# Halving all expert weights in a fixed order ahead of the first tile of a mixture-of-experts kernel

## What was changed

- All eight experts are halved in the order of their numbers, at constant addresses: experts 0 and 1 in lead step 4, experts 2 to 7 in lead step 5. The first tile waits for all 24 pieces. The order table, the table of positions and the register loads of addresses are gone.
- The first table of tiles is made in lead step 4 from the counts of three groups (5 tiles), further ones after groups 6 and 12 (up to tiles 17 and 41), and the last after group 16. Before, they were made from 4 groups (9 tiles), 8 groups (25 tiles) and 16.
- The buffer of rows to scatter has three places instead of two.
- The loads of the third and fourth pair of experts are issued one step earlier, as are the sums of squares of the weights.
- In the lead steps the turned rows go to PSUM banks 5 and 6, the graph products to banks 2 and 3 alone, and the order of the work of ScalarE and TensorE within a step is another.

```diff
-    ROUTED = LEAD - 1
-    EARLY = ROUTED * PER_GROUP - (E - 1)
-    COUNTED = 8
-    MID = COUNTED * PER_GROUP - (E - 1)
+    COUNTED = (3, 6, 12)
+    ENDS = tuple(c * PER_GROUP - (E - 1) for c in COUNTED)
+    EARLY, MID = ENDS[0], ENDS[-1]
+    ROWS = 3
...
-        rows = sb("rows", [P, 2, G, ROW], F32)
+        rows = sb("rows", [P, ROWS, G, ROW], F32)
...
+        def turn_bank(n, half):
+            return bank[LEAD_TURN[half] if n < LEAD else half]
+        def rows_free(engine, n):
+            if n >= ROWS:
+                engine.wait_ge(scattered[n % ROWS], 16 * TOP * G * (n // ROWS))
...
             load_ahead(3, 1)
+            load_weights(2)
...
-                if n + 2 < PAIRS:
-                    load_weights(n + 2)
+                if n == 0:
+                    load_weights(3)
...
-            def high_weights(q, pieces):
-                for piece in pieces:
-                    k, j = q * PAIR + piece // 3, piece % 3
-                    if piece == 0 and q == 0:
-                        act.wait_ge(scale_ready, 1)
-                        act.wait_ge(order_ready, 1)
+            def high_weights(k):
+                if k == 0:
+                    act.wait_ge(scale_ready, 1)
+                to, source = k * 2 * SLOT, (k + FREE) * SLOT
+                for j in range(3):
                     if k >= FREE:
                         act.wait_ge(w_low, (k - FREE) * 3 + j + 1)
-                    to = act.value_load(cut_to[0:1, k:k + 1], min_val=0, max_val=(E + FREE - 1) * 2 * SLOT)
-                    source = act.value_load(cut_from[0:1, k:k + 1], min_val=FREE * SLOT, max_val=(E + FREE - 1) * SLOT)
...
             def lead_step(n, par):                      # ScalarE
+                cutting = n == PAIRS
+                root(n + 1, 0, stats1_ready, std1_ready)
+                take_z(n, 2)
+                if cutting:
                     act.wait_ge(norm_ready, 1)
                     nc.scalar.activation(norm[:, 2:3], norm[:, 1:2], ACT.Sqrt).then_inc(root_ready, 1)
...
                 take_z(n, 3)
+                if cutting:
+                    high_weights(0)
+                normalise1(n + 1, 1 - par)
+                take_z(n + 1, 0)
+                take_z(n + 1, 1)
                 if not is_first(n):
                     take_rows(n - 1, 0)
+                if cutting:
+                    high_weights(1)
                 root(n, 1, stats2_ready, std2_ready)
...
                 normalise2(n, par)
+                high_parts(n, par)
+            def last_lead_step(n, par):
+                take_z(n, 2)
+                high_weights(2)
+                take_z(n, 3)
+                high_weights(3)
+                take_rows(n - 1, 0)
+                root(n + 1, 0, stats1_ready, std1_ready)
+                normalise1(n + 1, 1 - par)
+                high_weights(4)
+                root(n, 1, stats2_ready, std2_ready)
+                normalise2(n, par)
+                for k in range(5, E):
+                    high_weights(k)
...
             def step(n, par, kind):                     # ScalarE
-                    if cut_beside(n):
-                        high_weights(cut_beside(n), (2, 3))
...
-                    if cut_beside(n):
-                        high_weights(cut_beside(n), (4, 5))
...
-                    if cut_behind(n):
-                        high_weights(cut_behind(n), (0, 1))
...
-                table.link(nc.vector.tensor_tensor(past_coef[:, 0:n, :], past[:, 0:n, :],
-                                                   next_at[:, :].unsqueeze(1).to_broadcast([P, n, E]), ALU.mult))
-                table.link(nc.vector.tensor_reduce(tile_tmp[:, 4, 0:n], past_coef[:, 0:n, :], AX_X, ALU.add))
-                nc.vector.tensor_scalar(tile_weights[:, c0:c1], tile_tmp[:, 4, 0:n], lies_at[:, 0:1], None, ALU.add
-                                        ).then_inc(tiles_ready, 1)
+                nc.vector.tensor_scalar(tile_weights[:, c0:c1], tile_expert[:, c0:c1], float(E - 1),
+                                        float(2 * SLOT), ALU.min, ALU.mult).then_inc(tiles_ready, 1)
...
             def early_table():
                 table.link(nc.vector.memset(first[:, :], 0.0))
-                counted(1, SUM, 0)
-                cut_order()
-                lying()
+                counted(1, 0)
                 shared_out(EARLY, whole)
...
             def last_lead_step(n, par):                 # VectorE
-                largest()
                 route(n - 2, par)
-                scales()
+                residual(n, par, range(0, 2))
+                low_weights(2)
                 places(n - 2, par)
-                early_table()
-                residual(n, par, range(0, 2))
-                low_weights(0, (0, 1))
                 statistics1(n + 1, 1 - par)
                 residual(n, par, range(2, G))
                 take_rows(n - 1)
-                low_weights(0, (2, 3))
+                low_weights(3)
                 inverse(n + 1, 0, std1_ready, norm1_ready)
-                low_weights(0, (4, 5))
+                low_weights(4)
                 inverse(n, 1, std2_ready, norm2_ready)
+                for k in range(5, E):
+                    low_weights(k)
...
-                if is_first(i, EARLY):
-                    pe.wait_ge(w_low, 3 * min(i + 1, E))
+                if is_first(i):
+                    pe.wait_ge(w_low, 3 * E)
```

More of the change, by code:

```diff
@@ L80, in build @@
     INTERLEAVED = PER_STEP * (NG - LEAD)
-    assert ROUTED % 2 == 0 and COUNTED % 2 == 0 and PER_STEP * (COUNTED - LEAD) < EARLY - 2
-    assert EARLY < INTERLEAVED < MID - 2 and (NT - MID) % 2 == 0
-    assert PER_STEP == PAIR and EARLY >= E
+    assert all(PER_STEP * (c - LEAD) + 1 < end for c, end in zip(COUNTED[1:], ENDS)) and COUNTED[0] < LEAD
+    assert INTERLEAVED < MID - 2 and (NT - MID) % 2 == 0
+    ROWS = 3
+    MOST = max(b - a for a, b in zip((0,) + ENDS, ENDS + (NT,)))
     X_SCALE = 2.0 ** 11
@@ L184, in build @@
         ends = sb("ends", [P, E], F32)
-        past = sb("past", [P, NTP, E], F32)
-        past_coef = sb("past_coef", [P, NTP, E], F32)
+        past = sb("past", [P, MOST, E], F32)
+        past_coef = sb("past_coef", [P, MOST, E], F32)
         tile_expert = sb("tile_expert", [P, NTP], F32)
[L188 to L198, removed]
+        tile_tmp = sb("tile_tmp", [P, 4, NTP], F32)
         expert_tmp = sb("expert_tmp", [P, 2, E], F32)
@@ L232, in build @@
         pads_stored = sem("pads_stored")
-        scattered = [sem(f"scattered{i}") for i in range(2)]
+        scattered = [sem(f"scattered{i}") for i in range(ROWS)]
         rows_loaded = [sem(f"rows_loaded{i}") for i in range(2)]
@@ L348, in x_landed, with scattered_rows @@
             return (x_loaded[n], 16) if n < 4 else (x_loaded[par], 16 * ((n - par) // 2))
[L350 to L356, removed]
+        def turn_bank(n, half):
+            return bank[LEAD_TURN[half] if n < LEAD else half]
+        def scattered_rows(engine, groups):
+            for r in range(ROWS):
+                engine.wait_ge(scattered[r], 16 * TOP * G * ((groups + ROWS - 1 - r) // ROWS))
+        def rows_free(engine, n):
+            if n >= ROWS:
+                engine.wait_ge(scattered[n % ROWS], 16 * TOP * G * (n // ROWS))
         def is_first(n, k=1):
@@ L367, in y_bank, with counts_at @@
             return bank[TURN if is_last(i) and c == 0 else DOWN[par]][:, c * D:(c + 1) * D]
-        def gnn_bank(n, t):
-            return bank[LEAD_GNN[t] if n <= LEAD else 2 + t % 2]
+        def counts_at(times):
+            return bank[ROUTER][:, D:D + E] if times == 1 else bank[TURN][:, 0:E]
         block = ctx.enter_context(nc.Block())
@@ L408, in _ @@
             load_ahead(3, 1)
+            load_weights(2)
             def load_tile(i, par):
[L412 to L416, removed]
+                if isinstance(i, int) and i in ENDS[:-1]:
+                    times = ENDS.index(i) + 1
+                    sp.wait_ge(tiles_ready, times + 1)
+                    scattered_rows(sp, COUNTED[times])
                 at = sp.value_load(tile_row[0:1, bass.ds(i, 1)], min_val=0, max_val=E * REGION)
@@ L449, in first_tiles @@
                 sp.wait_ge(tiles_ready, 1)
-                for par in range(2):
-                    sp.wait_ge(scattered[par], 16 * TOP * G * ((ROUTED + 1 - par) // 2))
+                scattered_rows(sp, COUNTED[0])
                 load_tile(0, 0)
                 load_tile(1, 1)
-            phase1_steps(step, first_tiles, lambda: None)
+            phase1_steps(step, first_tiles, lambda times: None)
             sp.wait_ge(pad_at_ready, 1)
@@ L466, in _ @@
             sp.wait_ge(blank_stored, 16)
-            for par in range(2):
-                sp.wait_ge(scattered[par], 16 * TOP * G * NG // 2)
-            sp.wait_ge(tiles_ready, 3)
+            scattered_rows(sp, NG)
+            sp.wait_ge(tiles_ready, len(ENDS) + 1)
             with sp.Fori(0, (NT - MID) // 2) as i:
@@ L597, in stored @@
```

(91 more changed lines are left out.)

125 lines of the change are left out of this document (34 added, 91 removed).

## The computation

```python
x = x + gnn(layernorm(x), adj, weight, bias)     # x: (64, 128, 256); norm_adj @ (x @ weight) + bias
# second layer, on layernorm(x), T = 8192 tokens
logits = xt @ Wg + bg                            # (T, 8)
top_vals, top_idx = top_k(logits, 2)
top_probs = softmax(top_vals)
gate_w = zeros((T, 8)).at[arange(T)[:, None], top_idx].add(top_probs)
for each expert e:                               # W1, W3: (256, 512), W2: (512, 256)
    h = silu(xt @ W1[e]) * (xt @ W3[e])
    y = y + gate_w[:, e:e+1] * (h @ W2[e])
x = x + y
```

## Where the time went without the edit

| | before |
|---|---|
| median of 3 runs | 863.5 us (859.25 to 865.48) |
| profiled execution | 858.38 us |
| its span | 856.1 us |
| TensorE (PE) busy | 737.9 us, 86% |
| VectorE (DVE) busy | 546.3 us, 64% |
| ScalarE (ACT) busy | 417.8 us, 49% |
| GpSimd (POOL) busy | 411.1 us, 48% |
| mean granted TensorE clock | 0.941 of full speed |

### Its profile

The page is one execution under the profiler, slowest core; times in us unless marked ns, Lnnn a source line. Parts: engine busy times, 40 slices in busy tenths (PEclk is TensorE's granted clock), DMA queues, the critical chain, the costliest instruction groups (busy, mean ns, idle before and its releaser), DMA issues. The chain is left out here.

```text
span 856.1 us, 23500 instructions
## 1 busy us (share of the span) xinstructions
PE 737.9 (86%) x6607; PEld 635.9 (74%) x6608; DVE 546.3 (64%) x1938; ACT 417.8 (49%) x1003; POOL 411.1 (48%) x426
## 2 busy tenths in 40 slices
PE   4878329696779999999797999999999999999991
PEld 3657227475558888888676888888888888888881
DVE  4555667777867778877665566556556655665661
ACT  3653445676647667667632444344344434444430
POOL 2166704853718666767764343344334334433442
PEclk9989859798979999999978999999999999999997
DMA  8963233633425456545447544553454345445432
GB/s 289 374 240 122 99 81 96 144 71 94 86 67 140 112 115 127 126 114 126 96 96 139 77 62 62 75 73 55 72 75 69 57 73 75 61 64 75 72 46 31
DMA packets 149680, 88.32 MB, mean 103 GB/s; under 512 B 100209, under 2 KB 141298, under 8 KB 149618
## 3 DMA queue, kind: packets, MB, share of 16 engines
q1 hardware_dynamic: 122866, 51.08, 25.0%
q0 software_dynamic: 26752, 36.46, 23.7%
HBM read 21.89 MB, written 47.00 MB: 80 GB/s over the span
## 5 line engine op out<-in xcount | busy, mean ns | idle before, releaser
L1404 PE MATMUL bank<-xt,weights 128*128 128x256 f16 x3408 | 395.6, 277 | 23.5 <-issue 18.2
L1404 PEld LDWEIGHTS bank<-xt,weights 128*128 x3408 | 336.5, 99 | 69.5 <-issue 25.3
L566 POOL DMA_INDIRECT out_dram<-y,target x142 | 223.0, 1571 | 282.8 <-DVE y L1143 235.1
L639 ACT ACTIVATE silu<-bank,silu_scale 128x256 f32<-128x256 f32 x284 | 133.6, 471 | 204.5 <-PE bank L1404 169.4
L1373 PE MATMUL bank<-weights,shared 128*128 x1704 | 197.7, 273 | 0.8 <-issue 0.4
L1373 PEld LDWEIGHTS bank<-weights,shared 128*128 128x128 f16 x1704 | 165.6, 98 | 22.9 <-issue 3.3
L629 ACT CAST shared<-shared 128x256 f16<-128x256 f32 x284 | 113.6, 400 | 96.1 <-DVE shared L1120 95.8
L547 POOL DMA_INDIRECT routed<-rows,slot_index x128 | 126.6, 989 | 50.5 <-issue 50.5
L1120 DVE SCALAR_TENSOR_TENSOR shared<-bank,up_scale,silu 128x256 f32<-128x256 f32 x284 | 131.4, 481 | 23.2 <-ACT silu L639 20.0
L1106 DVE TENSOR_TENSOR shared<-shared 128x256 f16<-128x256 f32 x284 | 130.9, 461 | 16.0 <-ACT shared L629 2.5
L1100 DVE CAST target<-staged 128x2 uint32<-128x2 int32 x71 | 12.2, 171 | 141.9 <-DMA out_dram<-y,target 141.8
(11 more groups left out here) (168 smaller groups left out, 523.1 us busy)
## 6 DMA issues: line engine op xcount, KB each, us to landing
weights<-in_L_ffn_W_dram SPq DMA_DIRECT2D x24, 512.0 KB, 9.0
out_dram<-h SPq DMA_DIRECT2D x16, 512.0 KB, 3.5
xg<-in_x_dram SPq DMA_DIRECT2D x14, 512.0 KB, 5.3
out_dram<-y,target POOLq DMA_INDIRECT x142, 4.0
routed<-pad_rows SPq DMA_DIRECT2D x8, 264.0 KB
routed<-rows,slot_index POOLq DMA_INDIRECT x128
xt<-routed SPq DMA_TRANSPOSE x71
xr<-routed SPq DMA_DIRECT2D x71, 8.0 KB, 3.1
```

Source lines behind the costliest of these rows:

```text
L566: pool.indirect_dma_start(out, bass.IndirectOffsetOnAxis(ap=target[:, par, c:c + 1], axis=0), y[:, par, c, :], None, compute_op=ALU.add).t ...
L639: nc.scalar.activation(silu[:, hc % 2, :], bank[hc][:, 0:TILE], ACT.Silu, scale=silu_scale[:, 0:1]).then_inc(silu_ready, 1)
L1404: mm = nc.tensor.matmul(bank[hc][:, side * TILE:(side + 1) * TILE], halves[:, bass.ds(w + ((2 * side + a) * PIECE + k * HID + hc * P), P)] ...
```

## On the chip

The kernel now needs 3.9% less time.

| | before | after |
|---|---|---|
| median | 864.5 us (859.25 to 866.21, 4 runs) | 830.4 us (829.53 to 830.98, 4 runs) |
| ratio, 95% interval | | 0.961 (0.957 to 0.966) |
| span of the profiled execution | 856.1 us | 828.9 us |
| first tile's products begin | 133.76 us | 135.88 us |
| the three steps behind the first with tiles (7, 8, 9) | 112.8 us | 82.2 us |

The kernel became 34 us faster. The two profiled executions differ by 27.2 us, since that of before was among its faster ones; its rows add up as 2.1 - 30.6 + 1.1 us, with 0.2 us between the first tile and step 7, to -27.2 us.

What follows compares the result with a forecast made beforehand. TensorE was taken as held by VectorE and ScalarE until about 264 us, and paced by its own products later. The terms -24 + 9 + 6 - 2 = -11 us gave 852.5 us, with a range of 838 to 865 us.

Steps and rivals of the forecast that it cites:

- the balance of the move: Early stretch: moving 18 of 24 pieces ahead of the first tile removes about 24 us from three steps, adding less there.
- 24 us from the steps with tiles: Three steps halving experts and holding the second table: 30 us over three plain steps, about 24 us of it the 18 pieces'.
- 18 x 1.284 = 23 us of VectorE: Ahead of the first tile: VectorE's added time for 18 pieces, beside 18 x 1.148 = 21 us of ScalarE.
- half of VectorE's idle time: Ahead of the first tile: VectorE idle 55 - 35.89 = 19 us, half counted as fillable by the moved pieces.
- first tile, by the order table gone: Ahead of the first tile: without order and position tables VectorE saves 3.5 us of small operations and about 0.5 us behind.
- first tile, by the third row buffer and the rest of the new lead: Lead steps: the third row buffer and the new order may give back some 2 us.
- one more table, at twelve groups: Interleaved steps: one more table of tiles, costing about 6 us like the present one.
- A steady step: Step of one group and two tiles with nothing else in it: about 28 us, TensorE busy 27.13 us at full clock.
- The second table: In the three early steps: costs 5.00 us, for which the residual stops, plus some 1.5 us of slower products.
- 9 us later: First tile: comes 19 - 10 = 9 us later after the pieces, filled idle time and saved tables are counted.
- slower products, 1.5 us: Three early steps: some 1.5 us of slower products belong to the second table, beside its 5.00 us.
- the early stretch decides: Until about 264 us VectorE and ScalarE hold TensorE, later its own products set the pace; the change must pay early.

## Looking back

### Why the prediction was wrong

The prediction was 852.5 us, 11 us faster, with a range of 838 to 865 us. Measured was 830.4 us, 34 us faster: the direction was right, the size a third of the real one. The direction was right by luck, since the step that was to bring the gain brings next to nothing.

**The main cause.** About two thirds of the gain come from the form of the halving and hardly any of it from its place. In the kernel before, constant addresses without the order table brought the time from some 863 us to 839.2 us, with every piece of weights left in its place; putting back only the register loads of addresses gave 854.8 us. So the register loads cost 15.6 us and the order table about 6 us. In the new kernel, putting back the register loads alone cost 10.7 us (841.1 us). To move all the halving ahead of the first tile, alone, brought 3 us at best (859.1 us); to move it back in the new kernel left it at 826.6 us, no slower than 830.4 us.

**The step that failed: the balance of the move.** The prediction took 24 us from the steps with tiles for 18 pieces, and charged "18 x 1.284 = 23 us of VectorE" ahead of the first tile, less 10 us that were to fill half of VectorE's idle time there: 11 us gained. The charge was right, 22.8 us measured at constant addresses, but nothing was filled. VectorE's idle time ahead of the first tile is 39.4 us with the 18 pieces there and 38.4 us without them; in the old kernel it is 62.1 and 57.5 us. The idle time is in a chain of waits between the engines, and a piece put into the chain lengthens it. In the steps the move itself gave back 17.4 us, not 24 us.

**The term that was left out: the register loads.** They are in no busy time, and the prediction put them at nothing. The trace of before had the rows: in step 7, the second step with tiles, four pieces with 1.28 to 1.77 us of busy time each held VectorE for 9.1 us, 2.21 us of it ahead of the first, in which two register loads ran. At constant addresses the same four took 4.9 us.

The sum of the prediction against the profiled executions, which differ by 27.2 us, shows where each term went. The pairs of kernels are: before and before with constant addresses and no order table; that and the new kernel with the pieces spread again; that and after.

| term, us | predicted | measured |
|---|---|---|
| first tile, by 18 pieces ahead of it | 23 - 10 = +13 | +22.8 |
| first tile, by the order table gone (measured: and constant addresses) | -4 | -8.1 |
| first tile, by the third row buffer and the rest of the new lead | -2 | -12.6 |
| three steps behind the first with tiles | -24 | -30.6, of which -17.4 by the move, -10.5 by the constant addresses without order table, -2.7 by the rest |
| one more table, at twelve groups | +6 | within +1.1 behind these steps |
| between the first tile and the steps | | +0.2 |
| sum | -11 | -27.2 |

**The steps with tiles.** A steady step was taken as 28 us from a window with round ends; cut at the step's own start it is 25.4 us, so that the three steps had 36.6 us over steady ones, not 30 us, and kept 6.0 us. The second table, 6.5 us by the prediction, had two pieces of weights ahead of it on VectorE. With all pieces gathered ahead of the first tile and the table in the same step, that step is 3.9 us over a steady one. The step with the new table at twelve groups is 2.1 us over, not 6 us.

**The first tile.** Predicted was 9 us later, less 2 us for the new lead. Measured was 2.1 us later. That is a sum of large terms: with the pieces spread again the first tile comes at 113.1 us, 20.7 us earlier than before, and gathering them at constant addresses costs 22.8 us. The constant addresses and the missing order table gave 8.1 us of the 20.7 us, and the rest is the new lead. Against the prediction, the pieces cost 10 us more there and the rest of the change gave 15 us more; that the first tile came only 5 us from its forecast is chance.

**The third row buffer and the new lead.** The prediction gave them some 2 us together. The buffer alone is worth 3.4 us (833.8 us with two; not far beyond the noise). Before, ScalarE waited 5.01, 2.41 and 3.69 us for scatters in the lead; these rows were there to be read. The step from the kernel before with constant addresses (839.2 us) to after with the pieces spread again (826.6 us) is 12.6 us for the rest of the change; how the 9 us without the buffer divide among the first table at three groups, two experts halved in lead step 4 and the new order of ScalarE's and TensorE's work was not tried. That quarter of the gain stays without a shown cause.

**The clock.** The prediction counted slower products, 1.5 us, behind the table's wait alone. TensorE's mean granted clock in the three steps was 0.86 before and 0.98 after, where 0.5 and 1 are its two levels of 1.2 and 2.4 GHz. Before, behind a wait of 6.31 us for a piece, 48 products took 8.15 us at a mean granted clock of 0.65; at constant addresses, behind 3.74 us, they took 6.98 us at 0.77; and without a wait 5.40 us at 1.00. So these waits for a piece cost their own length and 1.6 to 2.8 us behind it. The Trainium skill, TensorE: Matmul & The Clock Gate, Part 1: The HAM clock gate, says that the array falls to 1.2 GHz when TensorE has been idle and that activity lets it up to 2.4 GHz; the trace agrees, with 0.65 behind the wait and 1.00 where TensorE had been busy.

Right was that the early stretch decides: all of the difference lies ahead of step 10, with 592.5 us behind it before and 593.6 us after. Ahead of the first tile VectorE became fuller, from 57.5 to 39.4 us idle, but this came with the constant addresses and the new lead, as it is 38.4 us with the pieces spread.

### What to carry to other kernels

An instruction whose address sits in a register is dearer than its own row: look at the gap ahead of it, from the end of the last operation to its start, and at the queue's rows of the lines that load the register. Where the data is the same in any order, constant addresses may be worth more than an order that is fitted to the data. When a change moves work and changes its form at once, price the two apart. Idle time in a chain of waits is not room for more work of that chain: here none of it was filled. And cut windows at the starts of steps that a timeline shows.

### What was not expected of the hardware

- A piece at a register's address holds VectorE for 9.1 us / 4 = 2.3 us beside the tiles, with 1.4 us of busy time (four pieces in step 7 of before: three of 1.28 us, one of 1.77 us). Taken over the kernel the loads cost 0.6 us a piece in one place (14.2 us later for 24 pieces ahead of the first tile) and 0.7 to 1.0 us in the other (11.9 us for 18 pieces in the steps, 5.7 us for 6 pieces in the lead).
- The first piece of a run is the dearest: 2.2 to 2.3 us of idle VectorE ahead of it in step 7, against 0.2 to 0.8 us ahead of the following ones. The trace of before shows why. Two register loads of 0.30 us or more each and the small rows behind them take at least 1.48 us from the start of the first load to the start of the piece (2.5 us at most), and ahead of each of the 24 pieces the last of these rows ends 0.05 to 0.06 us before the piece begins. For 19 of the 24 the first load starts only when the operation ahead of the piece has started, 0.01 to 0.02 us behind it; for the other five it starts 0.1 to 0.7 us ahead of that. Behind another piece, 1.28 us long, most of it is hidden, and at least 0.22 us are left; behind an operation of 0.16 us it was at least 1.34 us. So pieces follow each other every 1.50 us, against 1.21 us at constant addresses.
- The profile puts the 2.21 us down to ScalarE, which had made that piece's high half at least 3.8 us before it began: where queue rows fill the gap, the releaser that the profile names is not the cause.
- Ahead of the first tile of after, VectorE waited twice 3.18 us for high halves. ScalarE, in its turn, had waited 6.30 and 1.76 us for VectorE's shift, then normalised for 2.1 us, and only then made the first high half: the two engines wait for each other in a chain.
